# Expert steps of a graph and mixture-of-experts layer: row lists in a ring of four, two sets of gathered rows, biases and outputs, gathers two steps ahead

**Profile.** One profiled execution on the slowest core, in us unless ns is written; L12 is line 12 of the kernel. 1 busy time (PEld: TensorE's weight loads), 2 busy tenths in 40 slices (PEclk: granted clock), 3 DMA queues, 4 the chain that ended last, 5 costly groups with the idle time before them and its releaser, 6 DMA issues.

```text
span 1385.5 us, 22094 instructions
## 1 busy us (share of the span) xinstructions
PE 1320.5 (95%) x7401; PEld 1145.1 (83%) x7401; DVE 852.5 (62%) x1538; ACT 741.0 (53%) x1174; POOL 395.5 (29%) x493
## 2 busy tenths in 40 slices
PE   6999999999999999988799999999999989999995
PEld 5888888888888888877699997888988789888993
DVE  6555455455545545676667766667777566576762
ACT  7888722323232232335266566657675556665761
POOL 3333312222211222224223322222332223323321
PEclk9999999999999999998899999999999999999998
DMA  9999844555444454454295349466234674952322
GB/s 357 399 377 395 309 137 107 139 135 134 116 109 129 107 139 135 110 157 130 72 293 131 71 118 289 113 178 180 48 69 112 172 239 107 279 136 55 69 41 36
DMA packets 123109, 222.73 MB, mean 161 GB/s; under 512 B 22192, under 2 KB 56752, under 8 KB 123040
## 3 DMA queue, kind: packets, MB, share of 16 engines
q1 hardware_dynamic: 99920, 166.95, 38.5%
q0 software_dynamic: 23120, 54.90, 17.1%
HBM read 262.14 MB, written 30.96 MB: 212 GB/s over the span
## 4 chain that ended last, share of the span: by engine, by line
PE 38%; DMA 10%; issue 3%; DVE 2%; SPq 1%; ACT 1%; POOL 1%; POOLq 0%; DVEq 0%; ACTq 0%
PE bank L1383 12%; PE bank L1385 12%; PE bank L1384 12%; DMA x_g<-xln,list_g 2%; DMA w_raw<-we_in 2%; DMA out_rows<-y_sb,list_y 2%; PE bank L1507 2%; DMA list_g<-lists 1%; SPq L516 1%; DMA be_sb<-be_in 1%; DMA list_e<-lists 0%; DVE y_sb L1205 0%; POOL x_g L647 0%; ACT w_hi L886 0%; DVE y_sb L1207 0%
## 5 line engine op out<-in xcount | busy, mean ns | idle before, releaser
L1383 PE MATMUL bank<-zs,a_hi 128*128 128x512 f32 x676 | 268.2, 397 | 0.9 <-DVE a_lo L1019 0.6
L1385 PE MATMUL bank<-zs,a_lo 128*128 128x512 f32 x676 | 264.6, 391 | 0.0
L1384 PE MATMUL bank<-zs,a_hi 128*128 128x512 f32 x676 | 263.5, 390 | 0.0
L1383 PE MATMUL bank<-xe_hi,w_hi 128*128 128x256 f32 x832 | 236.7, 284 | 1.4 <-DVE xe_lo L1187 1.4
L1384 PE MATMUL bank<-xe_lo,w_hi 128*128 128x256 f32 x832 | 236.4, 284 | 0.0
L1385 PE MATMUL bank<-xe_hi,w_lo 128*128 128x256 f32 x832 | 236.3, 284 | 0.0
L886 ACT ACTIVATE w_hi<-w_raw 128x1024 fp32r<-128x1024 f32 x128 | 134.8, 1061 | 149.3 <-PE bank L1385 90.5
L1180 DVE TENSOR_TENSOR w_lo<-w_raw,w_hi 128x1024 fp32r<-128x1024 f32 x128 | 155.7, 1221 | 81.3 <-ACT w_hi L886 80.7
L1019 DVE TENSOR_TENSOR a_lo<-a_raw,a_hi 128x512 fp32r<-128x512 f32 (+1 forms) x182 | 116.6, 647 | 120.9 <-ACT a_hi L851 120.1
L1383 PE MATMUL bank<-w_hi,h_hi 128*128 128x512 f32 x472 | 189.5, 401 | 0.3 <-DVE h_lo L1212 0.3
L851 ACT ACTIVATE a_hi<-a_raw 128x512 fp32r<-128x512 f32 (+1 forms) x182 | 108.4, 597 | 147.9 <-PE bank L1385 138.3
(11 more groups left out here) (215 smaller groups left out, 2046.3 us busy)
## 6 DMA issues: line engine op xcount, KB each, us to landing
w_raw<-we_in SPq DMA_DIRECT2D x256, 512.0 KB
row_in<-adj_in SPq DMA_DIRECT2D x52, 832.0 KB, 7.0
a_raw<-adj_t_in SPq DMA_DIRECT2D x156, 256.0 KB, 3.3
x_in<-x_in SPq DMA_DIRECT2D x52, 256.0 KB, 4.8
be_sb<-be_in POOLq DMA_DIRECT2D x32, 256.0 KB, 3.7
out_rows<-x_in POOLq DMA_DIRECT2D x26, 256.0 KB, 3.8
xln<-x_n POOLq DMA_DIRECT2D x26, 256.0 KB, 4.4
a_raw<-adj_t_in SPq DMA_DIRECT2D x26, 128.0 KB, 2.9
```

The lines of the kernel that those rows point to most:

```text
L1383: pe.matmul(dst, a_h, b_h, start=start, stop=False)
L1384: pe.matmul(dst, a_h, b_l, start=False, stop=False)
L1385: return pe.matmul(dst, a_l, b_h, start=False, stop=stop)
```

**Timings so far.**

- median of 3 runs: 1387.37 us (1387.11 to 1387.69)
- the profiled execution: time, span: 1387.15 us, 1385.5 us
- TensorE matmul, weight load: 95%, 83% of the span
- VectorE, ScalarE, GpSimd: 62%, 53%, 29%
- queue of SyncE's loads, queue of GpSimd's: 38.5%, 17.1% of 16 DMA engines
- mean granted clock of TensorE: 0.984

**Task.**

```python
A = adj + eye;  deg = sum(A, axis=1)
A_hat = A * rsqrt(deg)[:, None] * rsqrt(deg)[None, :]
x = x + elu((A_hat @ layernorm(x)) @ w)
xf = layernorm(x)
gate_weights = softmax(relu(xf @ gw1 + gb1) @ gw2 + gb2)
top_w, top_idx = top_k(gate_weights, 2);  top_w = softmax(top_w)
combine = zeros((T, 8)).at[arange(T)[:, None], top_idx].add(top_w)
for e in range(8):                      # D = 512, H = 1024
    h = gelu(xf @ we1[e] + be1[e])
    out = out + combine[:, e:e+1] * (h @ we2[e] + be2[e])
return x + out
```

**Modification.** Lists go into a ring of four, in place of the separate lists for gather and scatter (the first two steps keep their own list); SyncE loads the list of a step one step ahead of its weights, once the scatters of an earlier user have landed. Gathered rows, both biases and the outputs have two sets each, with a semaphore for each set. GpSimd's order in a step becomes: both scatters of the step before, back to back, after a wait for those of the step before that; the second bias of the next step; the gather of the step after it. SyncE no longer waits for a gather before it issues weights (in the first step it loads here, the old code held all weights until the gather had landed). What is computed is the same.

```diff
-Step = namedtuple("Step", "n row small nth")
+LISTS = 4
+Step = namedtuple("Step", "n row side small nth set at")
...
+def set_of(s):
+    return max(s - EARLY + 1, 0)
+
+
 def step_of(s):
-    return Step(s, sum(tiles_of(v) for v in SMALL[:s]), SMALL[s], sum(SMALL[:s]))
+    row = [tiles_of(v) for v in SMALL]
+    return Step(s, sum(row[:s]), sum(row[s % 2:s:2]), SMALL[s], sum(SMALL[:s]), set_of(s), s)
...
+        y_sb = at("y_sb", [P, 2, SJ, D], F32)
...
+        x_g = at("x_g", [P, 2, SJ, D], F32)
...
+        be1_sb = at("be1_sb", [P, 2, HC], F32)
+        be2_sb = at("be2_sb", [P, 2, D], F32)
+        list_e = at("list_e", [P, EARLY, SJ, 2], I32)
+        list_r = at("list_r", [P, LISTS, SJ, 2], I32)
...
+        def wait_list(eng, st):
+            if is_early(st):
+                eng.wait_ge(early_ld, 16)
+            else:
+                eng.wait_ge(list_ld[st.at % LISTS], list_turn(st))
...
+        def wait_rows(eng, st):
+            eng.wait_ge(xg_ld[st.at % 2], 16 * (st.side + tiles_of(st.small)))
+
+        def list_of(st):
+            return list_e[:, st.n, :, :] if is_early(st) else list_r[:, st.at % LISTS, :, :]
...
-            def step_loads(st, rows_first=False):
-                s = st.n
+            def load_list(st):
+                row = sp.value_load(sched[0:1, st.n, 0:1], min_val=0, max_val=SLOTS - S_ROWS)
                 n = tiles_of(st.small)
-                row = sp.value_load(sched[0:1, s, 0:1], min_val=0, max_val=SLOTS - S_ROWS)
-                ex = sp.value_load(sched[0:1, s, 1:2], min_val=0, max_val=E - 1)
-
-                new = sp.value_load(sched[0:1, s, 2:3], min_val=0, max_val=1)
-                sp.wait_ge(xg_ld, 16 * st.row)
-                sp.dma_start(list_g[:, 0:n, :], lists[bass.ds(row, n * P), :]
-                             .rearrange("(p j) c -> p j c", p=P)).then_inc(lg_ld, 16)
-                if rows_first:
-                    sp.wait_ge(xg_ld, 16 * (st.row + n))
+                i = st.at % LISTS
+                sp.dma_start(list_r[:, i, 0:n, :], lists[bass.ds(row, n * P), :]
+                             .rearrange("(p j) c -> p j c", p=P)).then_inc(list_ld[i], 16)
+
+            def step_loads(st, prev, nxt=None):
+                if nxt is not None:
+                    if st.at + 1 - LISTS >= EARLY:
+                        sp.wait_ge(landed, st.n - 1)
+                    load_list(nxt)
+                ex = sp.value_load(sched[0:1, st.n, 1:2], min_val=0, max_val=E - 1)
+                new = sp.value_load(sched[0:1, st.n, 2:3], min_val=0, max_val=1)
                 for m in range(4):
-                    sp.wait_ge(w1_lo_done, 4 * (weights(s) - 1) + m + 1)
+                    sp.wait_ge(w1_lo_done, 4 * prev.set + m + 1)
                     load_weights(ex, new, m, we1, w1_raw, w1_ld)
-                sp.wait_ge(gelu_done, HC * s)
-                load_be1(ex)
-                sp.wait_ge(xg_ld, 16 * (st.row + n))
+                if st.at > EARLY:
+                    sp.wait_ge(gelu_done, HC * prev.n)
+                load_be1(ex, st)
                 for m in range(4):
-                    sp.wait_ge(w2_lo_done, 4 * (weights(s) - 1) + m + 1)
+                    sp.wait_ge(w2_lo_done, 4 * prev.set + m + 1)
                     load_weights(ex, new, m, we2, w2_raw, w2_ld)
 
-            step_loads(step_of(EARLY), True)
-            for s in range(EARLY + 1, LEAD):
-                step_loads(step_of(s))
+            load_list(step_of(EARLY))
+            for s in range(EARLY, LEAD):
+                step_loads(step_of(s), step_of(s - 1), step_of(s + 1))
             with sp.Fori(0, N_LOOP) as it:
                 for k in range(GROUP):
-                    step_loads(step_in(it, k))
+                    step_loads(step_in(it, k), step_in(it, k - 1), step_in(it, k + 1))
             for s in range(LEAD + N_LOOP * GROUP, STEPS):
-                step_loads(step_of(s))
+                step_loads(step_of(s), step_of(s - 1), step_of(s + 1) if s + 1 < STEPS else None)
...
-            def load_be2(ex):
-                pool.dma_start(be2_sb[:, :], be2[bass.ds(ex, 1), :]
-                               .rearrange("o n -> (o n)").partition_broadcast(P)).then_inc(be2_ld, 16)
-
-            def load_for_y(st):
-                n = tiles_of(st.small)
-                row = pool.value_load(sched[0:1, st.n, 0:1], min_val=0, max_val=SLOTS - S_ROWS)
-                ex = pool.value_load(sched[0:1, st.n, 1:2], min_val=0, max_val=E - 1)
-                pool.dma_start(list_y[:, 0:n, :], lists[bass.ds(row, n * P), :]
-                               .rearrange("(p j) c -> p j c", p=P)).then_inc(ly_ld, 16)
-                load_be2(ex)
+            def load_be2(ex, st):
+                b = set_of(st.at) % 2
+                pool.dma_start(be2_sb[:, b, :], be2[bass.ds(ex, 1), :]
+                               .rearrange("o n -> (o n)").partition_broadcast(P)).then_inc(be2_ld[b], 16)
 
             def gather(st):
-                if is_early(st):
-                    tokens = list_e[:, st.n, :, :]
-                else:
-                    tokens = list_g
-                    pool.wait_ge(lg_ld, 16 * (st.n - EARLY + 1))
-                if not (isinstance(st.n, int) and st.n == 0):
-                    pool.wait_ge(xe_ready, st.row)
+                tokens = list_of(st)
+                wait_list(pool, st)
+                if not (isinstance(st.n, int) and st.n < 2):
+                    pool.wait_ge(xe_ready, st.row - tiles_of(SMALL[st.at - 1]))
                 pool.sem_inc(waited, 1)
                 for jj in range(tiles_of(st.small)):
                     pool.indirect_dma_start(
-                        out=x_g[:, jj, :], out_offset=None, in_=xln[:, :],
+                        out=x_g[:, st.at % 2, jj, :], out_offset=None, in_=xln[:, :],
                         in_offset=bass.IndirectOffsetOnAxis(
-                            ap=tokens[:, jj, 0:1].bitcast(U32), axis=0)).then_inc(xg_ld, 16)
+                            ap=tokens[:, jj, 0:1].bitcast(U32), axis=0)).then_inc(xg_ld[st.at % 2], 16)
...
             def add_rows(st):
 
-                tokens = list_e[:, st.n, :, :] if is_early(st) else list_y
+                tokens = list_of(st)
+                if not is_first(st):
+                    pool.wait_ge(y_add, 16 * st.row)
+                pool.sem_inc(landed, 1)
                 for jj in range(tiles_of(st.small)):
                     pool.wait_ge(yw_done, st.row + jj + 1)
                     pool.sem_inc(waited, 1)
                     pool.indirect_dma_start(
                         out=out[:, :], out_offset=bass.IndirectOffsetOnAxis(
                             ap=tokens[:, jj, 0:1].bitcast(U32), axis=0),
-                        in_=y_sb[:, jj, :], in_offset=None, compute_op=ALU.add).then_inc(y_add, 16)
-                    pool.wait_ge(y_add, 16 * (st.row + jj + 1))
+                        in_=y_sb[:, st.at % 2, jj, :], in_offset=None, compute_op=ALU.add).then_inc(y_add, 16)
...
+            def step(prev, nxt=None, after=None):
+                add_rows(prev)
+                if nxt is not None:
+                    load_be2(pool.value_load(sched[0:1, nxt.n, 1:2], min_val=0, max_val=E - 1), nxt)
+                if after is not None:
+                    gather(after)
+
             gather(step_of(EARLY))
-            for s in range(EARLY - 1):
-                add_rows(step_of(s))
-            gather(step_of(EARLY + 1))
-            add_rows(step_of(EARLY - 1))
-            load_for_y(step_of(EARLY))
-            for s in range(EARLY + 1, LEAD):
-                gather(step_of(s + 1))
-                add_rows(step_of(s - 1))
-                load_for_y(step_of(s))
+            for s in range(1, LEAD):
+                step(step_of(s - 1), step_of(s + 1), step_of(s + 2))
             with pool.Fori(0, N_LOOP) as it:
                 for k in range(GROUP):
-                    gather(step_in(it, k + 1))
-                    add_rows(step_in(it, k - 1))
-                    load_for_y(step_in(it, k))
+                    step(step_in(it, k - 1), step_in(it, k + 1), step_in(it, k + 2))
             for s in range(LEAD + N_LOOP * GROUP, STEPS):
-                if s + 1 < STEPS:
-                    gather(step_of(s + 1))
-                add_rows(step_of(s - 1))
-                load_for_y(step_of(s))
+                step(step_of(s - 1), step_of(s + 1) if s + 1 < STEPS else None,
+                     step_of(s + 2) if s + 2 < STEPS else None)
             add_rows(step_of(STEPS - 1))
+            pool.wait_ge(y_add, 16 * (step_of(STEPS - 1).row + 1))
...
             def gelu(st, m):
 
                 hb = bank[2 + m]
-                act.wait_ge(be1_ld, 16 * weights(st.n) + 16)
+                b = set_of(st.at) % 2
+                act.wait_ge(be1_ld[b], set_turn(st))
...
             def weigh(st):
 
-                dve.wait_ge(be2_ld, 16 * weights(st.n) + 16)
-                if is_early(st):
```

(103 more changed lines are left out.)

**Outcome.** New time over old: 0.9822, so faster.

The changed kernel takes 1361.72 us (median, 1361.38 to 1363.07), against 1387.24 us of the kernel before in the same comparison: ratio 0.9822, 95% interval 0.9805 to 0.9839, or about 25 us less. The spans of the two profiled executions, 1385.5 and 1361.5 us, differ by 24.0 us.

A forecast was written before the change was run, and what follows sets the result against it. TensorE was taken to bound the expert steps, leaving its waits and the tail to win. Terms: 13.8 + 3.5 + 5.5 - 1.5 - 2 = 19.3 us of gain, hence 1368 us, range 1362 to 1377.

The forecast's parts named there:

- TensorE's later waits for gathered rows, 13.8 us: Expert steps, all row waits but the longest: 13.8 us should go with lists one step and gathers two steps ahead.
- The slow clock behind those waits, 3.5 us: Transposes and matmuls after the row waits: time at the slow clock goes too, 3.5 us gained, estimated from two stretches.
- 2 us of new waits behind the gathers: Expert steps: 2 us lost to waits on split weights or outputs that come up where gathers no longer hide them.
- 1.5 us lost at the first step whose list waits for the routing: First gather: 1.5 us lost as it shares the DMA engines with weights the old code held back.
- 5.5 us in the tail by the last second bias: After TensorE's last product: second bias is there early, so last weighing, scatter and landing move up 5.5 us.
- Slower, if weights and not gathers bound those places: Row-wait places: weight arrival limits, 13.8 us come back, first gather held by 10 us: about 1392 us; chance of slower 0.04.

**Why the forecast of 1368 us had the direction right, the size too small and the wrong reason for the late lists.**

The forecast was 19.3 us of gain; the kernel gained about 25 us, and the time, 1361.72 us, came out just under the low end of the stated range, 1362.

**The main cause of the gain is the second set of the first bias.** In the kernel before, one 4 KB bias had one buffer, and SyncE held its load until the activations of the step before were done. Everything behind it in SyncE's queue was held too: the second weights and the next step's list of rows. In the trace of the kernel before, one such place reads:

```profile
1106.26 0.35 SPq L519 DMA_DIRECT2D be_sb<-be_in  x1
1106.86 2.40 SPq L516 DMA_DIRECT2D w_raw<-we_in  x4
1112.07 0.34 SPq L541 DMA_DIRECT2D list_g<-lists  x1
```

The activations ended at 1106.1 us; then came the bias, 2 MB of weights, the list (issued at 1112.07, 6.3 us to land), the gather, and transposes at 1126.0, 3.9 us late. With the bias in two sets and the orders of SyncE and GpSimd otherwise as before, the kernel took 1365.3 us against 1387, and the steps 612.1 us against 634.6: the 22.5 us that the whole change wins there. With the hold alone put back into that kernel, it took 1384.5 us and the steps 632.9. SyncE stood 420 us in 30 such waits before, and in none after. The Trainium skill ("Trainium Architecture — The Big Picture", Inside one NeuronCore) states that each engine has an instruction stream of its own, and that the streams run in parallel and meet only through semaphores. The traces agree: in the place above SyncE's later loads went out only when its wait for ScalarE's activations was over.

**A second remedy overlaps with it.** With the hold still in place, GpSimd's scatters back to back and its second bias early took the steps from 632.9 to 618.4 us; with the hold gone the same two took them from 612.1 to 612.0. So the late rows can be mended from two sides, and of the two only the bias's second set mends them whole. By which way GpSimd's scatters and bias make up for a late list was not settled.

Point by point:

- **TensorE's later waits for gathered rows, 13.8 us, would go: right, but not by the lead that was named.** They went whole. The forecast laid this to lists one step and gathers two steps ahead. That step failed: with lists loaded in their own step and gathers one step ahead, and only the hold gone, they went as well, but for 0.8 us in one place (1363.0 us). The forecast did not see the hold, though the diff shows two sets of biases; that the change removed it along with the lead it did name was luck for the forecast.
- **The slow clock behind those waits, 3.5 us: right in kind, a little small.** The two steps behind the longest of those waits, 26.04 and 24.97 us, now take 23.3: 4.4 us, the granted clock 1.00 in place of 0.50 in the worst four microseconds.
- **2 us of new waits behind the gathers: none came.** From step 3 on TensorE waits nowhere for more than 0.8 us. Instead its waits for the copies of small steps fell from 3.1 to 0.8 us, which was not forecast. These two and the clock make most of the gap between 15.3 us forecast for the steps (13.8 + 3.5 - 2) and 22.6 measured; about 2 us of it these figures do not name.
- **1.5 us lost at the first step whose list waits for the routing, since its gather now runs beside weights: 2.1 us measured.** TensorE waited 12.2 us there, 10.3 in the kernel before, and the second of the gather's two DMAs took 6.53 us in place of 3.57. In four runs with the weights held until the gather had landed, as before, the wait was 9.1 to 9.3 us; in three with the weights let go, as in the change, it was 12.5 to 12.9. The Trainium skill ("DMA: Bandwidth & Descriptors", Issuing engines are not separate DMA queues) says that DMAs of different engines end up on the same 16 DMA engines and interleave; these waits agree with that.
- **5.5 us in the tail by the last second bias: 4.2 us measured.** VectorE's last weighing moved up by 5.4 us relative to TensorE's end. About 1.2 us was lost behind it: from the issue of the last scatter to the end took 8.4 us before and 9.6 after, and 9.2 to 9.6 in all seven runs with a part of the change undone. Why was not settled. The early bias is not the only way to this gain either: with the bias late and the scatters back to back the tail was 12.3 us, with the bias early and the scatters one by one 11.6, with both as before 15.2.
- **Slower, if weights and not gathers bound those places: did not happen.** It lay closer than the forecast says, though. The ring of lists put a wait for scatters into SyncE's queue ahead of the weights; with the scatters of the changed kernel waited for one by one, the weights came late and the kernel took 1370.7 us. In the changed kernel scatters back to back buy no time for the gathers; they pay for the ring.

So, once the bias has its second set, the list lead, the gather lead and the scatters back to back bring nothing measurable to the steps: 612.0 against 612.1 us.

What stays open: how much of the gain the whole change would keep with the hold alone put back into it, which was not run (with lists in their own step and gathers one step ahead as well, 6.4 of the 22.6 us of the steps were lost); and whether a kernel with the two bias sets alone is as fast as the whole change beyond the tail. Its ratio to the time before, 0.9833 (0.9787 to 0.9880), and that of the change, 0.9822 (0.9805 to 0.9839), overlap.

**What to carry to other kernels.**

When a transfer is late, look at what its queue waits for ahead of it before moving the transfer itself: the cheapest buffer in the queue (here 4 KB) can hold megabytes and a chain of gathers behind it, and the view of the queue's own waits names it in a line or two. A ring that takes a load ahead also needs a wait for its reuse; see which queue that wait lands in and what stands behind it. Where two things keep a chain late, taking one away can make the other look worthless or decisive, so try each with and without the other. A wait on the busiest engine costs more than its length where the clock falls behind it.

**What the runs showed of the hardware that was not expected.**

In the kernel before, TensorE's wait of 3.86 us for gathered rows was followed by at least 4 us at the lower clock (granted 0.50), and one of 2.70 us by a granted clock of 0.67 over the next 4 us. So 6.6 us of waits in these two places took 4.4 us more with them (26.04 and 24.97 us for steps of 23.32 and 23.31). With the first bias in two sets and the hold put back, waits of 2.50, 3.13 and 3.34 us were each followed by a granted clock of 0.57 to 0.67 over the next 4 us, and the steps behind them took 24.8 to 25.0 us. A wait of 2.30 us in the kernel before was followed by a granted clock of 1.00 and cost 0.2 us in the step behind it. What decides which wait brings the clock down was not tried.
